# An expert layer's row numbers copied by ScalarE, and an expert's number read behind the low half

## The diff under test

VectorE reads the experts' numbers of a tile (`experts_at`) after `x_lo` and no longer before it. The three copies `next_rows`, `next_gates` and `next_places` of a tile leave GpSimd's program and stand at the end of ScalarE's step, as activations. ScalarE waits there for the last transfer that reads the column which it overwrites; for `idx_s` that wait is new in the text, since GpSimd had waited for the same scatter ahead of its own next one.

```diff
@@ GpSimd
                 gather_x(q + 3, 1 - half)
                 if not isinstance(q, int) or q >= 1:
                     gather_gates(q - 1, 1 - half)
-                next_rows(q + 4, half, pair * 16 + 32)
                 if not isinstance(q, int) or q >= 3:
                     scatter(q - 3, 1 - half)
-                if not isinstance(q, int) or q >= 1:
-                    next_gates(q, half, None if isinstance(q, int) and q < 2 else pair * 16)
-                if not isinstance(q, int) or q >= 2:
-                    next_places(q - 2, half)
@@ ScalarE
+            def next_rows(q, half, landed):
+
+                alone(act, M["x"][half], landed)
+                act.activation(idx_x[:, half:half + 1], column(q), ACT.Copy).then_inc(M["idx"], 1)
+
+            def next_gates(q, half, landed):
+
+                if landed is not None:
+                    alone(act, M["g"][half], landed)
+                act.activation(idx_g[:, half:half + 1], column(q), ACT.Copy).then_inc(M["idxg"], 1)
+
+            def next_places(q, half, sent=None):
+
+                if not (isinstance(q, int) and q < 2):
+                    alone(act, M["scat"], 16 * (q - 1 if sent is None else sent))
+                act.activation(idx_s[:, half:half + 1], column(q), ACT.Copy).then_inc(M["idxs"], 1)
...
-            def tile_m(q, half):
+            def tile_m(q, half, pair):
...
                 x_hi(q + 1)
                 if not isinstance(q, int) or q >= 3:
                     m_norm(q - 3)
+                if isinstance(q, int) and q == 0:
+                    act.wait_ge(s_lst, LISTED)
+                    act.wait_ge(M["x"][1], 32)
+                next_rows(q + 4, half, pair * 16 + 32)
+                if not isinstance(q, int) or q >= 1:
+                    next_gates(q, half, None if isinstance(q, int) and q < 2 else pair * 16)
+                if not isinstance(q, int) or q >= 2:
+                    next_places(q - 2, half)
...
-            for q in (third_last(act), qe, qe + 1):
+            third = third_last(act)
+            for q in (third, qe, qe + 1):
                 m_sqrt(q)
                 m_norm(q)
+                if q is third:
+                    next_places(qe, 0, third)
+                elif q is qe:
+                    next_places(qe + 1, 1, qe)
@@ VectorE
                     m_scales(q - 3, 1 - half)
+                x_lo(q + 1)
                 if not fixed or q >= 2:
                     e, e_before = experts_at(q - 2)
-                x_lo(q + 1)
-                if not fixed or q >= 2:
                     add_b2(q - 2, e)
```

More of the change, by code:

```diff
@@ L487, in biases, with column @@
             dve.wait_ge(s_bstep, 4)
+        def column(q):
+            return lstq[:, q + AHEAD:q + AHEAD + 1] if isinstance(q, int) else lstq[:, bass.ds(q + AHEAD, 1)]
         def weights_ready(dve, n):
@@ L786, in _ @@
                         bass.IndirectOffsetOnAxis(ap=srcT[:, t:t + 1], axis=0)).then_inc(s_rows[t % FLY], 16)
-            def column(q):
-                return lstq[:, q + AHEAD:q + AHEAD + 1] if isinstance(q, int) else lstq[:, bass.ds(q + AHEAD, 1)]
             def next_rows(q, half, landed):
@@ L797, in next_rows @@
                 pool.tensor_copy(idx_x[:, half:half + 1], column(q)).then_inc(M["idx"], 1)
[L799 to L807, removed]
             def gather_x(q, half):
@@ L864, in _ @@
             next_rows(2, 0, 16)
-            next_gates(0, 0, None)
+            pool.tensor_copy(idx_g[:, 0:1], column(0)).then_inc(M["idxg"], 1)
             gather_x(2, 0)
@@ L878, in _ @@
             scatter(third_last(pool), 1)
-            next_places(qe, 0)
             scatter(qe, 0)
-            next_places(qe + 1, 1)
             scatter(qe + 1, 1)
@@ L1172, in _ @@
                     act.wait_ge(s_cnt, CNT_DONE)
-                tile_m(q, q % 2)
+                tile_m(q, q % 2, q // 2)
             qT = all_tiles(act)
@@ L1176, in _ @@
                 for half in range(2):
-                    tile_m(q2 * 2 + half, half)
+                    tile_m(q2 * 2 + half, half, q2)
             qe = last_but_one(act)
```

## What the kernel has to compute

```python
def reference(x, src, dst, ...):
    # graph part: two layers, each relu(h @ W_self + mean_of_neighbours(h) @ W_neigh + b)
    x = x + _L0_gnn_ref(_layernorm(x), src, dst, ...)
    # expert part, xf = _layernorm(x), (6250, 512), E = 8, D = H = 512
    topv, topi = jax.lax.top_k(xf @ Wg, 2)
    gate_w = softmax(topv)
    h = relu(einsum('td,edh->teh', xf, W1) + b1)
    y = einsum('teh,ehd->ted', h, W2) + b2
    y = (y - mean(y)) / sqrt(var(y) + 1e-05) * gamma + beta
    return x + sum over the two chosen experts of gate_w * y
```

## The kernel as it stood

| | |
|---|---|
| median of 3 runs | 2822.71 us (2822.32 to 2830.07) |
| profiled execution | 2826.28 us, span 2824.5 us |
| mean granted TensorE clock | 0.953 |
| busy over the span | PE 82%, DVE 58%, ACT 32%, POOL 68% |
| busy in 2500 to 2600 us | PE 95.97, DVE 74.71, ACT 62.16, POOL 63.45 us |

### One profiled run, no edit

How to read it: one execution, slowest core, us unless ns; L and a number is a source line. 1 busy time by engine, 2 the same in 40 slices (tenths; PEclk the granted TensorE clock), 3 DMA queues, 4 the chain that set the end, 5 groups by cost and what they waited for, 6 DMA issues and landing times.

```text
span 2824.5 us, 56167 instructions
## 1 busy us (share of the span) xinstructions
PE 2329.2 (82%) x11308; PEld 1314.7 (47%) x11309; DVE 1626.9 (58%) x3849; ACT 899.3 (32%) x1691; POOL 1930.4 (68%) x2240
## 2 busy tenths in 40 slices
PE   1287888888888886888988888888878999999995
PEld 0144444444444443555555555555554444445452
DVE  8755555546556443445445454544456777777775
ACT  6521111123333111111111111111115566666663
POOL 1477777777777775777777777777745666666664
PEclk9999998988999998999999999999989999999998
DMA  7788888889999876888888888888864655555443
GB/s 274 266 251 292 284 294 282 254 282 349 333 339 339 259 235 235 263 256 267 258 265 259 264 258 264 261 262 258 265 187 97 134 106 96 118 121 114 92 85 61
DMA packets 239135, 648.10 MB, mean 229 GB/s; under 512 B 46392, under 2 KB 48114, under 8 KB 235976
## 3 DMA queue, kind: packets, MB, share of 16 engines
q0 software_dynamic: 151472, 464.79, 57.2%
q10 hardware_dynamic: 66804, 129.34, 12.9%
q1 hardware_dynamic: 20772, 53.11, 5.5%
HBM read 552.17 MB, written 94.92 MB: 229 GB/s over the span
## 4 chain that ended last, share of the span: by engine, by line
POOL 43%; DMA 26%; issue 19%; DVE 4%; PE 4%; ACT 1%; SPq 1%; POOLq 1%; ACTq 0%; DVEq 0%
POOL store_all L784 42%; DMA out<-store_all,idx_s 13%; DMA store_all<-h_scratch,srcT 5%; DMA store_all<-xn_scratch,srcT 5%; DVE store_all L1835 2%; DMA m_g<-gate_scratch,idx_g 2%; PE ps L1930 1%; PE ps L2107 1%; SPq L422 1%; PE ps L1960 1%; PE ps L1961 1%; DMA ed_i<-in_dst 1%; ACT store_all L918 1%; ACT ln_out L918 0%; DMA xn_scratch<-store_all 0%
## 5 line engine op out<-in xcount | busy, mean ns | idle before, releaser
L784 POOL DMA_INDIRECT store_all<-xn_scratch,srcT x782 | 740.6, 947 | 260.0 <-issue 224.0
L784 POOL DMA_INDIRECT store_all<-h_scratch,srcT x782 | 742.4, 949 | 256.5 <-issue 224.9
L1960 PE MATMUL ps<-store_all,sel 128*128 x1680 | 677.1, 403 | 283.2 <-SPq L673 272.8
L1961 PE MATMUL ps<-store_all,sel 128*128 x1680 | 666.3, 397 | 0.0
L1960 PEld LDWEIGHTS ps<-store_all,sel 128*128 128x128 f16 x1680 | 171.7, 102 | 646.0 <-issue 587.3
L1930 PE MATMUL ps<-wts,sT 128*128 128x512 f32 x1176 | 430.4, 477 | 9.1 <-DVE sT L1475 9.1
L1930 PE MATMUL ps<-wts,aT 128*128 128x512 f32 x1176 | 409.3, 458 | 0.8 <-DVE aT L1481 0.8
L1433 DVE TENSOR_TENSOR sel<-ps,dstT 128x384 f16<-128x384 f32 (+2 forms) x602 | 303.3, 524 | 30.8 <-issue 23.3
L2107 PE MATMUL ps<-wts,m_xT 128*128 (+1 forms) x1224 | 287.2, 385 | 31.9 <-DVE m_xT L1734 31.7
L830 POOL DMA_INDIRECT out<-store_all,idx_s x102 | 165.0, 1618 | 201.6 <-DVE store_all L1835 178.3
L2107 PE MATMUL ps<-wts,m_hT 128*128 x1224 | 282.4, 381 | 5.9 <-DVE store_all L1798 5.9
(11 more groups left out here) (320 smaller groups left out, 3219.3 us busy)
## 6 DMA issues: line engine op xcount, KB each, us to landing
of_experts<-in_L_ffn_W ACTq DMA_DIRECT2D x66, 512.0 KB, 6.6
expert_weights_scratch<-store_all ACTq DMA_DIRECT2D x32, 512.0 KB
wts<-expert_weights_scratch SPq DMA_DIRECT2D x32, 512.0 KB, 5.7
of_experts<-xn_scratch ACTq DMA_DIRECT2D x49, 256.0 KB, 4.2
of_experts<-h_scratch ACTq DMA_DIRECT2D x49, 256.0 KB
store_all<-in_x ACTq DMA_DIRECT2D x49, 256.0 KB, 5.6
store_all<-xn_scratch,srcT POOLq DMA_INDIRECT x782, 4.4
store_all<-h_scratch,srcT POOLq DMA_INDIRECT x782, 4.1
```

Of the source, the lines that this page charges most:

```text
L784: pool.indirect_dma_start(rows[:, t % SLOTS, :], None, rows_d, bass.IndirectOffsetOnAxis(ap=srcT[:, t:t + 1], axis=0)).then_inc(s_rows[t % ...
L1960: pe.matmul(agg_p[p], sel[:, s, :], row[:, 0:D], start=k == 0, stop=False)
L1961: pe.matmul(agg_p[p], sel[:, s, :], row[:, D:2 * D], start=False, stop=False) \
```

## On the chip

New time over old: 1.0442, so slower.

The changed kernel takes 2947.61 us (median of 4 runs, 2947.33 to 2949.22) against 2822.52 us of the kernel before (4 runs beside it): ratio 1.0442, 95% interval 1.0428 to 1.0455, so 125 us slower.

What follows compares the result with a forecast made beforehand. TensorE set the pace before, at 6.46 us a tile; the change closes a loop through ScalarE's scatter wait, 7.3 us a tile. Adding 82 us over 98 tiles and some 8 us for start and tail gave 2912 us, range 2850 to 2950.

Steps and rivals of the forecast that it cites:

- a hold of about 3 us a tile: ScalarE, before relu: waits to overwrite the place column until the scatter of two tiles earlier lands, about 3 us a tile.
- the loop over two tiles: VectorE's bias addition through scatter, landing and ScalarE to the next bias addition: 14.6 us, or 7.3 us a tile.
- the start and the tail: Start and tail of the expert stage: some 8 us more, on top of 82 us over 98 tiles.
- The mis-sized term: Loop's end, after ScalarE's high half: 0.8 us for VectorE's low half before the next bias addition.
- the landing: Loop term from the scatter's issue until it has landed: 4.9 us.
- The read behind the low half: VectorE's read of experts' numbers moved behind the low half: can remove nearly all of TensorE's 27.9 us of waiting.
- the earlier low half: VectorE's low half, coming earlier once the read is behind it: already counted in the 82 us over 98 tiles.
- The relief of GpSimd: Copies taken from GpSimd: removes nothing from the path, as GpSimd still waits 1.71 us for VectorE ahead of a scatter.
- The case for the other side: GpSimd, freed of three copies, issues earlier; scatter lands before ScalarE waits: 2796 us; chance of over 0.3% faster 0.09.

## Afterwards

### Why the prediction was right in its direction and short in its size

**The main cause.** The change puts the copy of a tile's places at the end of ScalarE's step, behind a wait for the landing of the scatter of two tiles earlier. That scatter starts shortly before ScalarE comes to the wait (2.6 us in the tile near 2600 us), and it takes about 5 us to land. ScalarE runs in order, so the relu behind the wait is held too. In the changed kernel ScalarE stood 237.5 us there, 2.5 us a tile, and a tile took 7.71 us instead of 6.46. From the first to the last of the 102 scatters that came to 119 us, of the 125 us measured. It is shown twice by experiments. With that copy made one step later, so that its scatter was issued a tile earlier, and all else as in the change, the kernel took 2819.29 us (0.9982 of before). With that one copy alone moved to ScalarE it took 2959.15 us (1.0474).

**The loop and its size.** The prediction named this wait, with a hold of about 3 us a tile where 2.5 us were measured, and the loop over two tiles that it closes: bias addition on VectorE, scatter, landing, copy, relu and the other activations on ScalarE, low half, next bias addition. It summed the loop to 14.6 us. Measured it is 15.43 us, 7.71 us a tile instead of 7.3. Over 98 tiles that is some 40 us more than forecast, a little more than the difference between 2912 and 2947.61 us; the start and the tail, below, took less than forecast. The measured time lay inside the range of 2850 to 2950 us, but only 2.4 us below its upper edge. The mis-sized term is the last one: 0.8 us from the end of ScalarE's high half to the next bias addition, where 1.48 us were measured. The forecast ended this term with VectorE's low half, which does end 0.73 us behind the high half; the bias addition starts 0.74 us after that. The addition also waits for ScalarE's normalisation of the tile before it, 0.81 us long, which starts behind that same high half, and for TensorE's product of its own tile. Where the normalisation ended the wait (63 of 76 tiles) the term was 1.35 us, and where the product did (13 tiles) 2.08 us. VectorE's read of the expert's number, which stands in its program between low half and bias addition, has little part in it: its instructions run while the low half's pass still runs and end 0.11 us behind it on the mean. With the read put back ahead of the low half the term was 1.51 us, nearly the same. A smaller miss is the landing, 4.9 us in the forecast and 5.12 us up to the start of the copy.

**Start and tail.** The prediction added some 8 us for the start of the stage and its tail, without a working. From the first gather of rows to the first scatter the changed kernel took 41.7 us and the kernel before 36.5 us, 5.2 us more. There ScalarE stands 5.56 us ahead of its first copy of row numbers, until gathered rows have landed. No run tests whether that is the cause, but with only the copy of places on ScalarE the same stretch took 36.5 us. The tail, from the last scatter to the end, took 11.8 us in both.

**The landing.** The Trainium skill, DMA: Bandwidth & Descriptors, section Anatomy of one DMA, fits a transfer issued by GpSimd with about 2.0 us plus its bytes over 436 GB/s. An estimate from that page of the Trainium skill for this scatter of 256 KB is 2.6 us. The traces have medians of 4.8 to 4.9 us to landing, in every kernel, and the measurement decides. The same page of the Trainium skill, section Rules for kernel authors, advises to issue a DMA early and to wait on its semaphore late. The runs agree: with the wait one step later the kernel went from 1.0442 to 0.9982 of before.

**The read behind the low half.** The prediction said that this removes nearly all of TensorE's 27.9 us of waiting for the low half. Alone it brought the kernel to 2810.85 us (0.9952), 14 us less, and 12.5 us of the waits stayed. So the step was right in kind and about twice too large. The 27.9 us were of two kinds. The 43 short waits (14.7 us) went with the read, all but 1.0 us. The six long ones (13.2 us, now 11.6) start where VectorE stands until gathered gates have landed, and the read has no part in them. Within the slow loop the prediction gave the earlier low half no value of its own; it saved about 15 us there too (1.0442 against 1.0495 with the read left ahead), and TensorE could start its product 0.6 us sooner after the high half.

**The relief of GpSimd.** The prediction gave it no value on the path, and that held. From the end of VectorE's beta step to the scatter's start the mean was 0.89 us before and 0.88 us after, from the times of 70 tiles or more of each trace. The case for the other side was that a freed GpSimd issues scatters early enough for the wait to vanish. It did not come about, because the scatter waits for VectorE (248.1 us) and not for GpSimd's own work. Even with the wait out of the way, three copies on ScalarE (2819.29 us) were 8 us slower than three copies on GpSimd (2810.85 us), both with the read behind the low half. From the first to the last scatter the two kernels take the same, 647.4 and 646.9 us. From the first gather of rows to the first scatter it is 41.3 against 36.6 us, so about 5 of the 8 us lie in the start of the stage; the traces do not place the rest.

### What to carry to other kernels

An instruction of 0.2 us can be moved to an engine with plenty of idle time and still cost 4%: what counts is the wait in front of it, and when in the step that engine can afford to stand. Before such a move, find in the timeline when the transfer lands that the new wait asks for, and when the next urgent instruction of that engine is due. If the landing is later, put a step or another buffer between them, and add up the loop with every wait in it, also those for other engines. Before a total of waits is counted as gain, look at its single waits: they can have two causes.

### What the runs showed of the hardware that was not expected

- A copy of 128 row numbers took 0.19 to 0.20 us on ScalarE. On GpSimd the records of the copies for gates and places, right after a scatter, last 0.78 and 0.77 us and that of the copy for rows 0.22 us. But the first two start some 0.6 and 0.5 us before the scatter's record ends, and end 0.20 and 0.31 us behind it. So they need not be slower work, and the move gained nothing there.
- A read of one expert's number into a register takes VectorE's sequencer 0.68 us, as long as its pass over 128 x 512 numbers (0.69 us), and it starts while the instruction ahead of it still runs. Behind an instruction of 0.16 us, ahead of the low half, it left VectorE idle for 0.66 us a tile. Behind the low half's pass it ended 0.01 us after the pass with the read alone moved, and 0.11 us after it in the changed kernel, where some reads took longer (the load in it 0.30 to 0.96 us). Between the copy of places and relu, where ScalarE reads one behind an instruction of 0.2 us, stand 0.65 us of issue in one tile and 0.95 us in the next.
